# A two-layer gated block on one core: the prologue's transform of W2 rearranged

## What was changed

Five things, told as they are in the code:

1. In the prologue PE adds a quarter's part to six output blocks (0 to 5, `FIRST_BLOCKS`) as soon as that quarter is split (items `("p", u)`): 12 matmuls for each quarter. The ten other blocks are made one by one (items `("m", n)`, eight matmuls each), with other steps between them.
2. The high half is an ACT copy scaled by 1/64 (`("i", n)`). Then PE adds -64 times the high half to the same PSUM bank, one more matmul with a third matrix in `hads` (`("r", n)`), and ACT copies the bank, scaled by 1/64, as the low half (`("l", n)`). `had_low` on DVE is gone. The factor of the transform is now in `sc[:, 2]`.
3. The order of the prologue: the first piece of W1 (`("w", 0)`) is split after newton2 and not after num; the second after xh0 and not before norm2. xh0 waits for the low half of piece 0, whose staging it overwrites.
4. PE waits before the first chunk for 12 low halves and before the first `down` for all 16. The wait for the pieces of W1 and W3 stands ahead of bank A and of bank B apart.
5. x of group 0 is loaded in two transfers of half the columns each, and the statistics of the first two tiles wait only for the first.

```diff
+FIRST_BLOCKS = 6
-PROLOGUE = [... "kT1", ("q", 0), "e1", "k1", ("b", 3), ("q", 3),
-            ("b", 1), "den", "ln", ("q", 1), "rec", ("b", 2), ("q", 2), "num", ("w", 0), "mix", ("h", 0), "yT0", "add0",
-            ("h", 1), "yT1", "add1", "r2", "newton2", ("w", 1), "norm2", ("h", 2), "xT0", "xh0", "xl0", "xT1", "xh1",
-            "xl1", ("h", 3)]
+PROLOGUE = [... "kT1", ("q", 0), ("p", 0), "e1", "k1", ("b", 3), ("q", 3),
+            ("p", 3), ("b", 1), "den", "ln", ("q", 1), ("p", 1), "rec", ("b", 2), ("q", 2), ("p", 2), "num"]
+PROLOGUE += [(k, n) for k in "irl" for n in range(4)]
+PROLOGUE += ["mix", ("m", 6), ("m", 7), "yT0", ("i", 4), ("i", 5), ("i", 6), ("i", 7), "add0", ("m", 8), ("r", 4), ("r", 5), "yT1",
+             ("m", 9), ("r", 6), ("r", 7), ("l", 4), ("l", 5), ("l", 6), ("l", 7), "add1", "r2", ("m", 10), ("m", 11), ("i", 8), ("i", 9),
+             ("i", 10), ("i", 11), "newton2", ("w", 0), ("m", 12), ("r", 8), ("r", 9), "norm2", ("m", 13), ("r", 10), ("r", 11), "xT0",
+             ("l", 8), ("l", 9), "xh0", ("w", 1), ("m", 14), ("l", 10), ("l", 11), "xl0", "xT1", ("m", 15), "xh1", "xl1"]
+PROLOGUE += [(k, n) for k in "irl" for n in range(12, 16)]

-            sp.dma_start(xg(0), x_tm[0, :, :]).then_inc(x_in[0], 16)
+            sp.dma_start(xg(0)[:, 0:W // 2], x_tm[0, :, 0:W // 2]).then_inc(x_in[0], 16)
+            sp.dma_start(xg(0)[:, W // 2:W], x_tm[0, :, W // 2:W]).then_inc(s["x_rest"], 16)

-            def had_high(b):
-                act.wait_ge(s["had_out"], 4 * b + 4)
-                for a in range(4):
-                    act.activation(wj[:, 4 * b + a, 2, 0, :], bank(HBANKS[(4 * b + a) % 6]), ACT.Copy, scale=float(H) ** -0.5).then_inc(s["had_hi"], 1)
+            def block_high(n):
+                act.wait_ge(s["had_out"], n // 4 * 4 + 4)
+                act.activation(wj[:, n, 2, 0, :], bank(HBANKS[n % 6]), ACT.Copy, scale=1.0 / HS).then_inc(s["had_hi"], 1)
+            def block_low(n):
+                act.wait_ge(s["had_rest"], n + 1)
+                act.activation(wj[:, n, 2, 1, :], bank(HBANKS[n % 6]), ACT.Copy, scale=1.0 / HS).then_inc(s["had_lo"], 1)

                     a = 2 * int(step[2])                      # xh0, xh1 on ACT
+                    if a == 0:
+                        act.wait_ge(s["w_lo"], 1)

+            def transform(n, quarters):
+                for k in quarters:
+                    sign = bin(n % 4 & k).count("1") % 2
+                    for half in range(2):
+                        ins = te.matmul(bank(HBANKS[n % 6]), hads[:, sign, :], wj[:, n // 4 * 4 + k, 2, half, :],
+                                        start=(k == QORDER[0] and half == 0), stop=(k == QORDER[3] and half == 1))
+                if quarters[-1] == QORDER[3]:
+                    ins.then_inc(s["had_out"], 1)
+            def block_rest(n):
+                te.wait_ge(s["had_hi"], n + 1)
+                te.matmul(bank(HBANKS[n % 6]), hads[:, 2, :], wj[:, n, 2, 0, :], start=False, stop=True,
+                          skip_group_check=True).then_inc(s["had_rest"], 1)
...
+                elif item[0] == "p":
+                    te.wait_ge(s["const_in"], 16 * len(CONSTS))
+                    te.wait_ge(s["q_lo"], QORDER.index(item[1]) + 1)
+                    for n in range(FIRST_BLOCKS):
+                        transform(n, [item[1]])
+                elif item[0] == "m":
+                    te.wait_ge(s["had_lo"], item[1] - 5)
+                    transform(item[1], QORDER)
+                elif item[0] == "r":
+                    block_rest(item[1])
-            te.wait_ge(s["had_lo"], 16)
+            te.wait_ge(s["had_lo"], 12)
...
-                    if g == 0 and j % 4 == 0:
-                        te.wait_ge(s["w_lo"], 2 * (j // 4) + 2)
# and in up(), ahead of bank A (w = 0) and bank B (w = 1):
+                    if g == 0 and j % 4 == 0:
+                        te.wait_ge(s["w_lo"], 2 * (j // 4) + w + 1)
# and in down(): if n == 0: te.wait_ge(s["had_lo"], J)
```

More of the change, by code:

```diff
@@ L34 @@
 SH = 16.0
+HS = 64.0
 U_TOP = 80.0
@@ L83 @@
 GATES = {0: (31, 37, 38, 40, 40), 1: (51, 57, 58, 59, 59), 2: (61, 62, 62, 63, 63)}
-PROLOGUE = ["stats", "r0", "newton", "norm", ("b", 0), "kT0", "e0", "k0", "kT1", ("q", 0), "e1", "k1", ("b", 3), ("q", 3),
-            ("b", 1), "den", "ln", ("q", 1), "rec", ("b", 2), ("q", 2), "num", ("w", 0), "mix", ("h", 0), "yT0", "add0",
-            ("h", 1), "yT1", "add1", "r2", "newton2", ("w", 1), "norm2", ("h", 2), "xT0", "xh0", "xl0", "xT1", "xh1",
-            "xl1", ("h", 3)]
+FIRST_BLOCKS = 6
+PROLOGUE = ["stats", "r0", "newton", "norm", ("b", 0), "kT0", "e0", "k0", "kT1", ("q", 0), ("p", 0), "e1", "k1", ("b", 3), ("q", 3),
+            ("p", 3), ("b", 1), "den", "ln", ("q", 1), ("p", 1), "rec", ("b", 2), ("q", 2), ("p", 2), "num"]
+PROLOGUE += [(k, n) for k in "irl" for n in range(4)]
+PROLOGUE += ["mix", ("m", 6), ("m", 7), "yT0", ("i", 4), ("i", 5), ("i", 6), ("i", 7), "add0", ("m", 8), ("r", 4), ("r", 5), "yT1",
[3 rows of a table added]
+PROLOGUE += [(k, n) for k in "irl" for n in range(12, 16)]
 QORDER = [u for k, u in (x for x in PROLOGUE if isinstance(x, tuple)) if k == "q"]
@@ L204, in build @@
         eps = sb("eps", [P, 2], F32)
-        hads = sb("hads", [P, 2, P], F16)
+        hads = sb("hads", [P, 3, P], F16)
         idn = sb("idn", [P, P], F32)
@@ L245, in build @@
         names = """const_in hot_in idn_in gains_th dec_ready eu_ready zeroed
-            w_hi w_lo q_bf q_hi q_lo had_out had_hi had_lo spare_in
+            w_hi w_lo q_bf q_hi q_lo had_out had_hi had_rest had_lo x_rest spare_in
             v_in stats_done r0_done newton_done norm_done side_full e1_done scan_done den_done ln_done rec_done
@@ L702, in _ @@
                     run("pre", 0, item)
-                elif item[0] != "b":
-                    {"w": w_high, "q": q_high, "h": had_high}[item[0]](item[1])
+                elif item[0] in "wqil":
+                    {"w": w_high, "q": q_high, "i": block_high, "l": block_low}[item[0]](item[1])
             for g in range(NG):
@@ L806, in _ @@
             link(ve.tensor_scalar(sc[:, 0:2], gn[:, 0:2], -1.0, None, MUL))
-            link(ve.tensor_scalar(sc[:, 2:3], gn[:, 2:3], 1.0 / (SW * SH), None, MUL))
+            link(ve.tensor_scalar(sc[:, 2:3], gn[:, 2:3], HS * float(H) ** -0.5 / (SW * SH), None, MUL))
             link(ve.tensor_scalar(sc[:, 3:4], gn[:, 3:4], 1.0 / (SW * SH), None, MUL))
@@ L846, in run @@
                     tile_stats(g, (0, 1))
+                    if kind == "pre" and g == 0:
+                        ve.wait_ge(s["x_rest"], 16)
                     tile_stats(g, (2, 3))
@@ L1001, in w_low @@
                 ve.scalar_tensor_tensor(w_dst(u, 1), four(wstage[u]), SW, w_dst(u, 0), MUL, SUB).then_inc(s["w_lo"], 1)
[L1003 to L1007, removed]
             def unit_low(u):
@@ L1046, in _ @@
                     run("pre", 0, item)
-                else:
-                    {"b": butterflies, "w": w_low, "q": q_low, "h": had_low}[item[0]](item[1])
+                elif item[0] in "bwq":
+                    {"b": butterflies, "w": w_low, "q": q_low}[item[0]](item[1])
             for g in range(NG):
@@ L1251, in down @@
                 te.wait_ge(s["hl_done"], n + 1)
+                if n == 0:
+                    te.wait_ge(s["had_lo"], J)
                 if j == 0 and g >= 1:
@@ L1470 @@
             a["L1_ffn_w2"].transpose(0, 2, 1).reshape(E, IC, P, D)], 1).reshape(NU * P, U),
-        "had": np.stack([h, -h], 1).astype(np.float16),
+        "had": np.stack([h, -h, -HS * np.eye(P)], 1).astype(np.float16),
         "ident": np.eye(P, dtype=np.float32),
```

## The program it belongs to

```
x = x + tanh(g_xattn[0]) * wkv(layernorm(x), ctx)          # a decaying scan over time, per channel
x = x + tanh(g_ffn[0])   * ffn0(layernorm(x), W1, W2, W3)  # 512 -> 2048 -> 512
x = x + tanh(g_xattn[1]) * wkv'(layernorm(x), ctx)
x = x + tanh(g_ffn[1])   * moe(layernorm(x), ...)          # 8 experts, two per token
# ffn0: hid = silu(x W1^T) * (x W3^T); hid = fwht(hid) / sqrt(2048); out = hid W2^T
```

## The kernel as it stood

| | |
|---|---|
| runs | 1419.4 us median of 3 (1414.12, 1419.4, 1424.12) |
| profiled execution | 1425.31 us, of it span 1422.5 us |
| busy: PE, DVE, ACT, POOL | 1230.7 (87%), 728.5 (51%), 472.1 (33%), 216.1 us (15%) |
| mean granted PE clock in the span | 0.951 of full |
| prologue: start to the first `up` matmul | 110.20 us |

### Profiler output for the unedited kernel

The page is one execution under the profiler, slowest core; times in us unless marked ns, Lnnn a source line. Parts: engine busy times, 40 slices in busy tenths (PEclk is TensorE's granted clock), DMA queues, the critical chain, the costliest instruction groups (busy, mean ns, idle before and its releaser), DMA issues. The chain is left out here.

```text
span 1422.5 us, 18562 instructions
## 1 busy us (share of the span) xinstructions
PE 1230.7 (87%) x5738; PEld 577.4 (41%) x5739; DVE 728.5 (51%) x1196; ACT 472.1 (33%) x618; POOL 216.1 (15%) x233
## 2 busy tenths in 40 slices
PE   1278889899998999989617779999999999989995
PEld 0033344444454444545203434444444444434442
DVE  7865886978769788696673512111221221212211
ACT  2335556465564654655332101111111111111110
POOL 0000000000000300003210341311231222322222
PEclk9999999999999999999858889999999999999998
DMA  6032486694954978539879367799999999994343
GB/s 264 30 118 83 148 279 186 206 282 135 325 162 145 194 179 281 193 133 273 215 187 264 70 114 195 147 162 148 186 187 160 192 136 180 165 192 87 74 77 58
DMA packets 241007, 242.35 MB, mean 170 GB/s; under 512 B 149824, under 2 KB 154176, under 8 KB 237824
## 3 DMA queue, kind: packets, MB, share of 16 engines
q1 hardware_dynamic: 100944, 168.54, 40.5%
q10 hardware_dynamic: 127200, 50.87, 23.4%
q0 software_dynamic: 12800, 22.15, 8.2%
HBM read 138.71 MB, written 69.65 MB: 146 GB/s over the span
## 5 line engine op out<-in xcount | busy, mean ns | idle before, releaser
L1380 PE MATMUL PS<-weights,xs 128*128 x1728 | 382.7, 382 | 11.3 <-DMA xs<-X 4.7
L1244 PE MATMUL PS<-xs,weights 128*128 128x512 f16 x1536 | 353.2, 387 | 13.2 <-DVE sg L1021 5.3
L1380 PEld LDWEIGHTS PS<-weights,xs 128*128 128x128 f16 x1728 | 170.1, 98 | 219.0 <-issue 18.5
L1244 PEld LDWEIGHTS PS<-xs,weights 128*128 128x128 f16 x1536 | 151.7, 100 | 202.7 <-issue 13.4
L1141 DVE SCALAR_TENSOR_TENSOR A<-A,PS 128x1024 f32<-128x1024 f32 x36 | 44.0, 1221 | 309.9 <-PE PS L1380 243.3
L1256 PE MATMUL PS<-weights,hs 128*128 128x512 f16 x768 | 184.1, 392 | 0.0
L760 ACT ACTIVATE A<-PS 128x1024 f32<-128x1024 f32 x36 | 36.9, 1024 | 354.0 <-issue 178.2
L1256 PEld LDWEIGHTS PS<-weights,hs 128*128 128x128 f16 x768 | 76.9, 101 | 91.5 <-issue 10.6
L1012 DVE SCALAR_TENSOR_TENSOR halves<-raw,halves 128x512 f16<-128x512 f32 x138 | 91.8, 687 | 41.7 <-ACT halves L582 41.4
L1152 DVE TENSOR_SCALAR V<-PS,outl 128x512 f32<-128x512 f32 x36 | 27.0, 751 | 155.9 <-PE PS L1394 106.6
L445 POOL TENSOR_SCALAR rt<-mv 128x4 f32<-128x4 f32 x16 | 3.7, 229 | 656.0 <-DVE mv L815 656.0
(11 more groups left out here) (184 smaller groups left out, 1210.7 us busy)
## 6 DMA issues: line engine op xcount, KB each, us to landing
weights<-e SPq DMA_DIRECT2D x96, 512.0 KB, 5.8
raw<-ew SPq DMA_DIRECT2D x138, 256.0 KB, 4.1
e<-halves SPq DMA_DIRECT2D x138, 256.0 KB, 3.8
X<-ew SPq DMA_DIRECT2D x54, 256.0 KB, 4.3
e<-X SPq DMA_DIRECT2D x54, 256.0 KB, 3.8
V<-ctx_cm ACTq DMA_DIRECT2D x7, 1024.0 KB, 6.5
X<-w ACTq DMA_DIRECT2D x4, 1024.0 KB, 5.2
out<-X ACTq DMA_DIRECT2D x4, 1024.0 KB, 9.8
```

The costliest lines, as they stand in the source:

```text
L1244: ins = te.matmul(bank(bk), wj[:, j, w, a, c * P:(c + 1) * P], xs[:, g % 2, b, c, :], start=(k == 0 and c == 0), stop=(k == 2 and c == C - 1))
L1380: ins = te.matmul(bank(n), xTt[k][:, b, c, :], weights_of(off, 2 * I // NT * c + n, a), start=(c == 0 and m == 0), stop=(c == C - 1 and m ...
```

## Measured

New time over old: 0.9939, so faster.

The change makes the kernel a little faster: 1413.16 us median of 11 runs (1407.89 to 1421.59) against 1422.23 us of 11 runs of the kernel before (1414.12 to 1429.94). The ratio of the runs is 0.9939, 95% interval 0.9918 to 0.996, so 6 to 12 us less. In a later measurement the same two kernels gave 0.9944 (0.9913 to 0.9974). The gain is real and under 1%. The forecast was 8.0 us, ratio 0.9944.

A forecast was written before the change was run, and what follows sets the result against it. The bound was taken as the prologue's chain to the first `up` at 110.20 us, mostly DVE's, not PE's. Tail 6.3 plus chunk 0's 1.8 gave 8.1, taken as 8.0: 1411.4 us on the median, range 1403.5 to 1418.

The forecast's parts named there:

- The quarters: Prologue, PE: 12 matmuls left after the last quarter's split, not 32; done by 67.2 us where before 71.8.
- The queue behind: Prologue, ACT: block copies and piece 0's high half hold norm2 until 86.0 us; xl0 ends 96.3, before 96.9.
- The tail and the clock: From xl0 to `up`: gain 8.8 us at PE's full rate, 6.3 at half rate; half rate taken, `up` at 103.9.
- The 1.8 us for chunk 0's better clock: Chunk 0: PE is at work just before, so its low clock there may go; 0 to 1.8 us more gain.
- two transfers for x: Start of the prologue: costed at 0, covered by k0's wait for V until 19.47; ends -1.8 and +0.5 us.
- one of the signs that I had named as speaking against me: Prologue, DVE: an effect of the divided x on the start of k0, forecast still at 19.5 us.
- Low halves to ACT: Prologue, DVE: 2.48 us of low halves no longer before each add; add1 starts at 76.5, 7.8 us earlier.
- DVE works without a pause from 60.12 us: Prologue of the kernel before: DVE's chain of work, through mix, low halves and adds to newton2 at 88.84, has no pause.
- 4 per us: PE's transform in the prologue: 4 matmuls per us read as the slow clock's rate, taken as 0.43 us per matmul.
- A: Prologue, PE: the clock never rises in the divided transform; `up` at 117, 7 us slower, 1426; 8 in 100.
- B: Group 1's stretch, 125 to 178 us: the gain is given back, 0 to 4 us left, 1417; 15 in 100.
- C: Full rate in the tail, no low clock in chunk 0, 2.04 us at the fifth chunk: 12.6, 1406.8; 15 in 100.

The follow-up runs named there:

- the halves apart: Changed kernel with x in one transfer, both first pieces' high halves on ACT behind the last quarter's, low halves on DVE behind newton2; 1403.56 us, ratio 0.990.
- the last one: As the halves apart, but DVE makes the low halves of blocks 12 to 15, without their extra products; 1409.25 us, ratio 0.9868 to the kernel before.

## Afterwards

### Why the prediction was right, and where it was not

**The quarters.** Predicted: ACT's first copy at 66.1, add0 73.4, add1 76.5. Measured: 66.81, 73.96, 77.00, each 0.5 to 0.7 late, and so is what starts them: V is used 0.65 us later than in the kernel before and the last quarter is split 0.65 later. Undoing the quarters alone takes 6.3 us off again. Right.

**The queue behind.** I named ACT's own work ahead of norm2 as what is late next, 86.0; measured 86.33. xl0 was predicted to start at 95.1; measured 95.63, no earlier than in the kernel before. So the whole gain at `up` is that of the tail, as the prediction had it. This was the step that made the forecast small, 8 us, where add1 alone would have suggested more. The run with the halves apart confirms it from the other side: with that work moved and x in one transfer, 9.2 us come.

**The tail and the clock.** I took the half rate and 103.9 for `up`; measured 104.52, with xT1 in 1.97 us (predicted 1.97) and block 15 in 3.47 (predicted 3.4). The 1.8 us for chunk 0's better clock came as well: from `up` to the product 5.45 us and not 7.14. The sum 6.3 + 1.8 = 8.1 stands against 5.68 + 1.69 = 7.37 measured at the product.

**The term that was off: two transfers for x.** I costed it at 0 with V's wait as cover, and named 0.5 as the worst. The cover works for the gain (the statistics did end 0.6 us earlier and it was worth nothing), but V was issued 0.74 us later, of which 0.47 are the second issue and 0.27 the slower issue of W2's last quarters, and V is on the path. My forecast that k0 would still be at 19.5 was wrong, and with it one of the signs that I had named as speaking against me came true. Of the 0.73 us between 8.1 and 7.37, 0.62 lie at `up`, about the size of this term; 0.11 lie in chunk 0.

**Low halves to ACT.** My ladder counted 2.5 us of relief ahead of each add as gain. At add1 the run with the low halves on DVE is 3.8 us later and not 5. I did not ask what the same step adds in the tail, and so had not seen that it is worth next to nothing at `up`. As measured the changed kernel is 0.5 us later there than the run with the low halves on DVE; with block 15 at the same rate in both it would be some 0.3 us earlier (an estimate from the 3.47 and 2.69 us). The sum came out right because I had worked out the copies and products of the tail as they are, without comparing them with the other choice.

**Two readings that were wrong.** I wrote that DVE works without a pause from 60.12 us. It does until 79.6 us. Then it waits for ACT's copies, and again 1.48 us for POOL ahead of newton2, so between the adds the chain was that of PE and ACT and not DVE's work alone. The row of the kernel before:

```profile
81.95 2.48 DVE L1007 SCALAR_TENSOR_TENSOR weights<-PS,weights 128x512 f16<-128x512 f32 x4 [2.33 <-ACT weights L596]
```

And the counts of the earlier trace rows are not matmuls begun per us, for in a stretch of 1 us those that reach over its edges count too. Over 74.20 to 81.10 us the same view has 34, two of them transposes at the edges, so 4.6 matmuls per us, where its stretches of 1 us have 7 or 8. So "4 per us" is a sign of the slower rate but not its size, and the 0.43 us per matmul does not follow from it. It was near the truth all the same: the first quarter's 12 matmuls took 5.28 us in the changed kernel, 0.44 each, and block 15 took 3.47, 0.43 each.

**The rivals.** A, the clock stays low: the row of 68 to 86 us has it at 1.00 with 17.80 of 18 us busy. Not so. The rule of the Trainium skill that stood beside it (TensorE: Matmul & The Clock Gate, "HAM oscillation — how this bites in real kernels") is seen only at idle times of 2.0 us and more, and not at all of these: the transposes behind the idle time of 3.84 us in the kernel before took 1.06 us. The shortest behind which the clock fell are the 2.02 us at 161.4 us and the 2.04 us ahead of the fifth chunk in that kernel, where it stood at 0.50 from 149 to 152 us. B, the gain is given back: the shift is 7.38 us at the fifth chunk, 7.42 behind the loop and 6.5 at the first expert matmul. Not so for the changed kernel. C needed three things at once; the low clock in chunk 0 did go, the tail stayed at half rate, and at the fifth chunk PE's wait ahead of B grew from 1.20 to 3.90 us, so nothing was gained there, as forecast.

**What stays open.** The loop is not quite rigid. From yT1 of group 1 to the wait behind the loop the kernel before takes 531.1 us, the changed kernel 531.1 and 531.4, but the arrangement with the halves apart 528.4 and the last one 537.9. So of the last one's 16.1 us at `up` only 10.9 are left behind the loop: rival B, for that arrangement. A single wait of PE for DVE near 680 us is 4.8 us in the one and 10.7 in the other; it does not explain everything, since it is 6.2 us in the kernel before and 9.5 in the changed kernel, whose loops are equally long. The three arrangements in which DVE makes the low halves behind block 15 have the three longest loops of the eleven traces (534.1, 535.3 and 537.9 us, the others 528.4 to 532.5; the kernel before, in which these low halves are done ahead of `up`, is among the others). Each has only one profiled execution, so I can't say whether these low halves, the earlier start or chance makes the differences.

### What to carry to other kernels

When a long list of matmuls waits for the last of several inputs, let PE do each input's share when it comes, and spread what is left over the gaps of the steps behind. Here that, with only the first twelve low halves awaited ahead of the loop, brought `up` 4 us further forward than the whole change did; spreading the blocks without the early shares brought nothing. Before work is moved to another engine, look where that engine idles: the two pieces' high halves cost some 9 us at `up` ahead of norm2 and xl0, together with their low halves and the second transfer, and nothing in ACT's 6 us of idle time. And where a step trades an engine's work for a hand-over, follow it to the last place where it occurs: in the middle it was hidden, in the tail every hand-over stood on the path.

### What the runs showed of the hardware that I had not expected

- An idle time of 2.52 us on PE stands ahead of xT0 in six traces. The full rate lasted through the eight transposes and block 14 in two (1.06 and 1.89 us, both of the changed kernel). In three it fell after the transposes had begun (1.06 to 1.25 us, block 14 in 3.43 to 3.54), in one before (1.94 and 2.65). The transposes behind the 3.84 us in the kernel before ran at full rate, while its 12 matmuls behind 2.04 us took 4.45 us and not 2.75. After 0.7 us of idle time ahead of a transpose PE kept its rate all four times; after 4.7 and 5.5 us it was at half all three times.
- The granted clock in the record is not always the rate. The kernel before began its 32 matmuls at 62.55 us at the slower rate, and the record has the clock at 1.00 there; the changed kernel's burst at 63.21 is as slow and has 0.50.
- Splitting one load of 1 MB near the head of SP's queue in two moved the use of a load issued six places behind it by 0.7 us (19.57 to 20.28 in the mean), though the bytes ahead of it were the same. Each issue takes SP some 0.47 us from one start to the next.
- ACT's four copies from PSUM to float16 take 2.02 to 2.10 us, DVE's four low halves of the same tiles 2.45 to 2.48 us.
